# Feed-forward: first half of the second product spread over slots 2 to 29 instead of 2 to 24, with other places for the output evictions and the diagonal product

### What is the reference?

```python
xn = _layernorm(x)                       # x: 16 x 2048 x 1024
x + attn(xn, Wk, Wq, Wv, Wo, bo) + ffn(xn, w1, conv_w, conv_b, w2)

def ffn(x, w1, conv_w, conv_b, w2):      # hidden size 4096
    h = bit_linear(x, w1)                # tokens rounded to 8 bits, weights to -1, 0, 1
    h = depthwise_conv1d(h, conv_w, conv_b)   # over 3 neighbouring tokens
    h = silu(h)
    return bit_linear(h, w2)             # max |h| of a token sets its scale

def act_quant(x):                        # inside bit_linear
    scale = 127.0 / jnp.clip(jnp.max(jnp.abs(x), axis=-1, keepdims=True), 1e-05)
    return jnp.clip(jnp.round(x * scale), -128, 127) / scale
```

### Which lines change?

The first half's 32 steps are spread over 28 slots (2 to 29) where they took 23 (2 to 24). ScalarE evicts the first half one iteration before the last pair's silu (p = 14; before, p = 12), just ahead of the middle tap of the last pair. It evicts the second half after the 14th of 16 casts, where it came after the 16th. The product that spreads the scales (L891) is put one step earlier in the second half.

```diff
-A_FROM, A_TO = 2, 25
+A_FROM, A_TO = 2, 30
...
-                if k == 15:
+                if k == 14:
                     pe.wait_ge(S["m_dg"], gt + 1)
                     pe.matmul(pb[7], self.ones, self.macc, start=True, stop=True
                               ).then_inc(S["m_bc"], 1)
...
             for p in range(NHP):
-                if gt and p == A_TO // 2:
+                if gt and p == A_TO // 2 - 1:
                     self.act_out(ac, gt - 1, 0)
                 if p + 1 < NHP:
                     self.act_centre(ac, gt, p + 1)
                 self.act_silu(ac, gt, p)
...
                 ac.copy(self.h2q[:, p * 1024:(p + 1) * 1024], self.qa[p % 4]
                         ).then_inc(S["q_cv"], 1)
-            if gt:
-                self.act_out(ac, gt - 1, 1)
+                if gt and p == NHP - 3:
+                    self.act_out(ac, gt - 1, 1)
```

### What did one profiled run look like?

One profiled execution on the slowest core, in us unless ns is written; L12 is line 12 of the kernel. 1 busy time (PEld: TensorE's weight loads), 2 busy tenths in 40 slices (PEclk: granted clock), 3 DMA queues, 4 the chain that ended last, 5 costly groups with the idle time before them and its releaser, 6 DMA issues.

```text
span 1937.1 us, 30020 instructions; the slowest of 8 cores (1917.7 to 1937.1 us)
## 1 busy us (share of the span) xinstructions
PE 1635.6 (84%) x9690; PEld 800.3 (41%) x9772; DVE 1400.8 (72%) x2064; ACT 1094.3 (56%) x1634; POOL 120.0 (6%) x163
## 2 busy tenths in 40 slices
PE   3777776899977778888579898998989989999997
PEld 1343444444444443434234343443444434444432
DVE  5874656778767767777988788788787887977820
ACT  4755354777621233436677666766666666765620
POOL 1110000000010000000000100001000000000001
PEclk9998998999988889999889999999999999998877
DMA  9629443994282345548600745807547075381613
GB/s 204 165 74 198 150 152 98 218 221 145 88 179 101 107 133 160 183 152 125 89 1 1 95 63 69 89 1 93 66 66 79 14 93 66 54 81 25 64 24 44
DMA packets 61753, 195.22 MB, mean 101 GB/s; under 512 B 6656, under 2 KB 9120, under 8 KB 56224
## 3 DMA queue, kind: packets, MB, share of 16 engines
q0 software_dynamic: 27024, 69.21, 29.8%
q1 hardware_dynamic: 34576, 124.09, 20.4%
HBM read 168.11 MB, written 77.61 MB: 127 GB/s over the span
## 4 chain that ended last, share of the span: by engine, by line
PE 54%; DVE 19%; issue 12%; ACT 8%; DMA 5%; DVEq 1%; ACTq 0%; SPq 0%; POOL 0%; POOLq 0%
PE pp L909 20%; PE pp L858 15%; PE pp L782 4%; PE pp L687 3%; PE pp L756 3%; PE pp L523 3%; DVE rs L1320 2%; DVE rs L1336 2%; DMA rs<-x 2%; ACT ag L1634 2%; ACT rs L1648 1%; DMA wr<-Wv 1%; DVE rs L1314 1%; DMA wr<-w2T 1%; DMA wr<-w1T 1%
## 5 line engine op out<-in xcount | busy, mean ns | idle before, releaser
L909 PE MATMUL pp<-wr,ag 128*128 128x512 fp8e4 x2048 | 510.2, 399 | 16.1 <-ACT rs L1648 16.1
L858 PE MATMUL pp<-rs,wr 128*128 128x512 bf16 x2048 | 485.8, 386 | 21.5 <-DVE rs L1402 10.3
L909 PEld LDWEIGHTS pp<-wr,ag 128*128 128x128 bf16 x2048 | 208.6, 102 | 291.3 <-issue 110.8
L858 PEld LDWEIGHTS pp<-rs,wr 128*128 128x128 fp8e4 x2048 | 200.5, 99 | 265.5 <-issue 51.5
L1696 ACT ACTIVATE rs<-rs,cb_sb,cw_sb 128x512 f32<-128x512 f32 x256 | 194.8, 809 | 139.0 <-DVE rs L1336 138.9
L1336 DVE TENSOR_TENSOR rs<-pp,rs 128x1024 f32<-128x1024 f32 x128 | 156.4, 1222 | 130.6 <-PE pp L858 129.8
L1658 ACT ACTIVATE hx<-rs 128x512 f32<-128x512 f32 x256 | 159.8, 629 | 53.2 <-DVE rs L1320 49.4
L1634 ACT CAST ag<-rs 128x1024 bf16<-128x1024 int16 x128 | 133.7, 1045 | 91.7 <-DVE rs L1402 81.4
L1320 DVE SCALAR_TENSOR_TENSOR rs<-rs,cw_sb 128x512 f32<-128x512 f32 x256 | 180.1, 744 | 0.0
L1314 DVE SCALAR_TENSOR_TENSOR rs<-rs,cw_sb 128x512 f32<-128x512 f32 x256 | 179.7, 743 | 0.0
L1402 DVE TENSOR_TENSOR rs<-hx,pp 128x1024 int16<-128x1024 f32 x128 | 145.5, 1212 | 26.7 <-PE pp L891 26.7
(11 more groups left out here) (159 smaller groups left out, 1754.2 us busy)
## 6 DMA issues: line engine op xcount, KB each, us to landing
wr<-w1T SPq DMA_DIRECT2D x32, 1024.0 KB, 5.1
wr<-w2T SPq DMA_DIRECT2D x32, 1024.0 KB, 5.6
rs<-x SPq DMA_DIRECT2D x32, 512.0 KB, 6.2
out<-rs SPq DMA_DIRECT2D x32, 512.0 KB, 2.8
out<-x POOLq DMA_DIRECT2D x8, 2048.0 KB, 25.5
out<-bo POOLq DMA_DIRECT2D x8, 2048.0 KB, 38.4
out<-rs POOLq DMA_DIRECT2D x64, 256.0 KB, 7.7
xq_sp<-rs SPq DMA_DIRECT2D x32, 256.0 KB, 3.8
```

The costliest lines, as they stand in the source:

```text
L858: ins = pe.matmul(pb[4 + 2 * (g % 2) + j], self.w1f[:, kc * DH + hc * 128: kc * DH + hc * 128 + 128], xq[:, kc], start=(kc == 0), stop=(kc ...
L909: ins = pe.matmul(self.pb[tb], self.h2q[:, hc * TT + tb * 128: hc * TT + tb * 128 + 128], self.w2f[:, hc * D + half * 512: hc * D + half * ...
```

### How long did it take before?

| What | us |
| --- | --- |
| Time, median of 3 runs (lowest to highest) | 1925.41 (1924.51 to 1925.77) |
| Profiled execution: its own time; span of its slowest core | 1938.69; 1937.1 |
| Busy over the span: TensorE / VectorE / ScalarE | 1635.6 / 1400.8 / 1094.3 |
| One group, stretch 1478.0 to 1602.5: TensorE / VectorE / ScalarE busy | 116.49 / 99.78 / 85.26 of 124.50 |
| of it 1478.0 to 1546.5 (slots with second product) | 68.05 / 53.01 / 45.81 of 68.50 |
| of it 1546.5 to 1572.5 (slots without; the last maxima) | 20.27 / 25.42 / 19.79 of 26.00 |
| of it 1572.5 to 1594.0 (second half, quantization) | 21.49 / 15.85 / 11.51 of 21.50 |
| of it 1594.0 to 1602.5 (next group's first slots) | 6.68 / 5.50 / 8.16 of 8.50 |
| Mean of one cast, L1634 (page) | 1.045 |

### What was predicted before the run?

TensorE was taken to set the pace while slots carry second product, VectorE after slot 24. Gains of 1.6 + 4.6 + 1.3 = 7.5 us a group, 52 us in seven, gave 1873, rounded up to 1875 us, range 1858 to 1898.

### Did it help?

New time over old: 0.9743, so faster.

The changed kernel takes 1876.70 us in the median against 1925.13 us for the kernel before, measured beside it: ratio 0.9743, 95% interval 0.9729 to 0.9756. That is 48.4 us less; 1875 us had been forecast. (One of its four executions, at 2051.53 us, was in a slower state of the chip and is left out of the ratio; the other three took 1875.37 to 1876.89 us.)

What follows compares the result with a forecast made beforehand.

Steps and rivals of the forecast that it cites:

- The wait for the last maximum: Before the transposes: spreading makes a pair 5.4 us, so VectorE's last maximum comes 4.5 us earlier.
- Not all of it reached TensorE: Second half waits for evictions, 2.5 us standing and perhaps 1.4 at lower clock; transposes come about 1.6 us earlier.
- The strongest way to slower: Stop before second half drops the clock for twelve steps: 10.4 us a group against 7.5, about 1945 us; slower 0.05.
- The wait for the second half's evictions: Transposes to restart: evictions two casts earlier end the wait, TensorE's own work sets the restart, 4.6 us earlier.
- 1.3 us a group for the full clock at the restart: At the restart, eight matmuls taking 3.26 us would take 1.73, regaining 1.3 us.
- 2 us more added for new waits: On the total: 1873 us rounded up to 1875 for what new waits take.
- the spreading product one step earlier: After the transposes: one step less and the full clock before the spreading product give 3 us.

Runs made afterwards that it cites:

- the late eviction: The changed kernel with the second half's evictions put back after the 16th cast: 1883.89 us, ratio 0.9787 to the kernel before.

### Why was the prediction right, and which of its terms were off?

The change took the kernel from 1925.1 to 1876.7 us, and the forecast was 1875. The main cause: in each group TensorE no longer stands at two places. Ahead of the transposes it had waited 5.73 us for VectorE's last maximum, and the 16 matmuls behind that wait had run at a lower clock (5.84 us; with the spread alone they took 3.62). Ahead of the next group's first step of second product it had waited 1.22 us and three times 0.20 us for ScalarE's evictions. A new wait for evictions, 1.53 us and three times 0.20 us ahead of the second half of the second product (its other 512 output columns), takes part of this back. Both places had to go: the spread alone (the first half's 32 steps of four matmuls over slots 2 to 29) gave 29.0 us, the other places alone (the earlier eviction of the second half and the earlier spreading product) 24.3, all together 48.4.

The stretches below are those of core 4, cut at the transposes and at the restart, which is the first matmul of the hidden layer behind a group's first step of second product.

- **The wait for the last maximum.** The forecast said that spreading the first half lets VectorE finish earlier, because TensorE's pace of 5.9 us a pair kept it idle 1 us a pair, after which VectorE alone set the end. That is what happened. From restart to last maximum core 4 went from 92.9 us (once 94.3) to 88.6 us in each of six groups, 4.4 less where 4.5 had been forecast. VectorE's waiting for the first product fell from 117.2 to 68.5 us, and TensorE's 5.73 us ahead of the transposes vanished. With the spread alone that wait was gone too; with all but the spread 5.74 us stayed.

- **Not all of it reached TensorE.** The forecast took 4.5 us down to 1.6, since the second half must wait for evictions that now stand late: 2.5 us of standing and 1.4 at the lower clock. How the 1.6 follows from these it does not say: 4.5 less both is 0.6, and the 5.74 us of the old wait less both is 1.8. Measured: 2.1 us of waiting (1.53 and three times 0.20), 1.3 to 1.7 us for the lower clock in five of six groups, and 1.4 to 3.1 us gained from restart to transposes, 14.5 us over the seven groups. The spread of these values is the clock. In the one group of six where it did not fall, 45 matmuls behind the wait took 9.87 us at a granted clock of 1.00; in another, over nearly the same stretch, it was 0.86, a mean between the levels of 1.2 and 2.4 GHz:

```profile
1420.80:1432.40 11.60, 11.60 (x47) 4.90 (x48) 8.43 (x12) 6.43 (x11) 3.82 (x5) 0.86 1.04 160
1537.80:1547.50 9.70, 9.70 (x45) 4.45 (x46) 7.86 (x11) 5.86 (x9) 3.28 (x4) 1.00 0.75 178
```

  These are busy times by stretch; the granted clock is the third number from the end. The strongest way to slower, the lower clock for all twelve steps in every group and 10.4 us lost, did not come: the clock fell in most groups, but for part of the twelve steps only.

- **The wait for the second half's evictions.** The forecast said that evicting two casts earlier leaves TensorE's own slots as the limit, and gave 4.6 us a group from transposes to restart, or 32.2 us in seven. Measured: 4.2 to 5.1 us, 27.5 us in six groups, and 5.9 us behind the last transposes, together 33.4.

- **A term that was mis-sized: 1.3 us a group for the full clock at the restart.** It rested on one restart with eight matmuls in 3.26 us. Of the six restarts on core 4 only one was like that (94.5 us to the transposes, the others 93.1), so it was worth about 1.4 us once and not 9.1 us in all. Of the 14.5 us from restart to transposes 13.1 are then left for the term above, where seven times 1.6 is 11.2.

- **The sum.** The terms add up to 52.5 us; the same stretches measured 47.9 on core 4. Larger gains elsewhere made up 3.1 of the 7.7 us that the term at the restart was too large. The forecast of 1875 had 2 us more added for new waits, which no row gave. That it came within 2 us of the measured time is in part luck: the falls of the clock in five groups cost 7.1 us on core 4, and with the late eviction the same wait brought only one in six groups.

- **A reason that was not one: the spreading product one step earlier.** The forecast counted it within 3 us ahead of the spreading product. Put back at step 15 in the changed kernel, the time was 1877.3 us, the same: from transposes to restart it took 24.8 us either way. Once the evictions are early, casts and quantization end before TensorE needs them. With the evictions late and the first half spread, the step made 12.4 us of difference (1896.3 with step 15, 1883.9 with step 14), but most of it is not the step's own. Core 4's spans differ by 8.9 us. Only 3.8 us lie between transposes and restart, where the wait for the evictions went from 1.22 to 0.36 us. From restart to transposes, where the step does not stand, it was 11.0 us: behind the same wait ahead of the second half the clock fell in all six groups with step 15 and in one of six with step 14, and at the restart in two against none. (Ahead of the first transposes and behind the last, 5.9 us went the other way.) What decides in which groups the clock falls stays open.

- **The parts overlap.** Spread alone 29.0, other places alone 24.3, together 48.4. On core 4 the overlap is between transposes and restart: six groups gained 14.1 us with the spread alone, 18.3 with the other places alone and 27.5 with both, 4.9 less than the two added. A likely reason, which no run separates: the spread gives the full clock behind the transposes, so that the step saved by the other places is no longer one at the lower clock. From restart to transposes both gained more than the two added (14.5 against 9.0 and 1.6), by the clock again.

What bounds the groups now is TensorE: in the stretch 1455.0 to 1571.5 of the changed kernel, one whole group at a granted clock of 1.00, it is busy 114.37 of 116.50 us.

### What carries over to other kernels?

Work that fills one engine can be spread so that the engine which sets the end later never runs dry: where a producer is ahead at the end of a stage and its consumer waited in the middle, move the producer's filler work later. Follow each wait to where it goes: the last maximum came 4.4 us earlier, but the next wait, for evictions, let 1.4 to 3.1 of it through. A step that is moved off a wait is worth its time only while the chain behind it ends last: with late evictions one step cut that wait from 1.22 to 0.36 us, with early ones it was worth nothing. And a difference in time is not all the step's own until the stretches are compared: most of what the late evictions' step seemed to give, 12.4 us, were falls of the clock elsewhere in the group.

### What did the runs show of the hardware?

TensorE's clock fell behind some short waits and not behind others of the same length. With the spread alone, the same wait of 1.22 us and three of 0.20 stood ahead of two restarts; the busy times by stretch around them (granted clock third from the end):

```profile
1577.70:1583.00 5.30, 4.64 (x12) 1.62 (x13) 0.00 (x0) 3.21 (x7) 4.64 (x5) 0.68 0.74 83
1458.90:1464.20 5.30, 4.57 (x19) 1.94 (x20) 1.09 (x1) 3.29 (x7) 4.62 (x5) 1.00 0.66 47
```

In the same 5.3 us, 12 matmuls are recorded in one case and 19 in the other. The eight matmuls of such a restart took 3.3 to 3.4 us instead of 1.89 in one to three of six groups of a core with the spread alone, in one or two before, and in none in the changed kernel, which has no wait there. Behind the 5.73 us ahead of the transposes the kernel before had a granted clock of 0.64 over 7.55 us, and 16 matmuls took 5.84 us where 3.62 is the time at the full clock. The Trainium skill, TensorE: Matmul & The Clock Gate, section HAM oscillation — how this bites in real kernels, tells of the same pattern: waits for DMA between blocks of matmuls put the array back to the lower clock, and the next block starts cold. The traces here agree for the long wait, though it is one for VectorE; for the short ones they show both outcomes, so that one group's price must not be multiplied by the number of groups.
